# One half-precision row for the softmax shift, and two attention loops written out

## The chip, the cores and the metric

The kernel runs on one core of a Trainium2 chip. Its time is the device time of one execution in microseconds (us), taken several times; the median counts. One further execution was recorded by the profiler, and all rows of traces here are from that one. PE is TensorE (its weight loads are PEld), DVE is VectorE, ACT is ScalarE, POOL is GpSimd, SP is SyncE. L12 is line 12 of the kernel.

## The reference

A batch of 8 sequences of 100 tokens with 128 features attends to itself and then to 1444 context rows (16 heads of 8 features, softmax over the keys); later, after a feed-forward layer, it attends to the same context again (16 heads of 64 features) and goes through experts. What matters here:

```python
scores = jnp.einsum('bhse,bhte->bhst', q, k) * scale      # 3 attentions of this kind
p = jax.nn.softmax(scores, axis=-1)
o = jnp.einsum('bhst,bhte->bhse', p, v)
...
logits = jnp.einsum('...ihj,...khj->...hik', q, k) * scale # the second cross attention
logits = logits + neg_inf[..., None, :, :]
probs = jax.nn.softmax(logits, axis=-1)
```

A softmax does not change when the same number is subtracted from all scores of a row. The row's maximum is the usual one; a number near it does as well, as long as the exponentials stay in range.

## The kernel before, in words

Three phases hold attentions: self attention, cross attention 0 (the first over the context) and cross attention 1 (the second). Each has a block per engine; an engine runs its instructions in the order in which they are written, and engines meet at semaphores.

**The shift.** Scores are made transposed, keys on partitions, so the maximum of a row of scores can't be taken from them. PE therefore makes rough scores first, with queries on partitions (the "n" jobs, L831 and L1345). DVE takes the maximum of each (L990, L1530), and over the chunks of keys with the sign turned (L627). The negated maximum, in full precision, is then written as three half-precision parts whose sum it is: `float16_parts` does five DVE operations for it (L629 to L637), each waiting for the one before; in self attention `shift_parts` does (L183 to L187). PE turns the parts by a product with the identity (the "m" job, L835, L1349, L411), DVE copies the product out (L999, L1541, L532), and SP starts a DMA that puts it into three rows under the stacked queries (L700, L1272, L359). The keys have ones in those rows, so that the real score product (L871, and L1410 in cross attention 1) subtracts the maximum on its way. `SHIFT = 3` is the number of rows.

**Jobs beside the batch.** While PE works on batch b, it also does the jobs that prepare batch b + 1: transposes ("tr"), keys ("k"), values ("v"), rough scores ("n"), and last the turn of the shift ("m"), placed at the 22nd of 24 steps in cross attention 0. In cross attention 1 the heads go in two halves of 12 steps each, and there is an "m" job per half. A step is one tile of the keys: scores for half the heads or all of a unit, the exponential on ACT, and the product with the values two steps later. In cross attention 1 DVE also takes the low half of the probabilities (L1561) in each step, POOL adds them up (L1319), and once per batch POOL writes the additive mask of the next batch (L1300).

**The loops.** `run_sequences` (L596) writes batch 0 and batch 7 out and puts batches 1 to 6 into a loop of three rounds with two batches each, on PE, ACT and DVE, and on POOL in cross attention 1. SP has loops of its own (L719, L1284). In a loop, thresholds and addresses depend on the batch, so each engine computes them in registers.

Of the kernel before, what the change touches and what calls it, by code (L numbers as in the profile page):

```python
# [20 lines left out]
SHIFT = 3  # L21
# [158 lines left out]
def shift_parts(core, link, parts, psum, rest):  # L180

    nc = core.nc
    link(nc.vector.tensor_copy(parts[:, 0, :], psum))  # L183
    link(nc.vector.tensor_tensor(rest, psum, parts[:, 0, :], ALU.subtract))
    link(nc.vector.tensor_copy(parts[:, 1, :], rest))
    link(nc.vector.tensor_tensor(rest, rest, parts[:, 1, :], ALU.subtract))
    return nc.vector.tensor_copy(parts[:, 2, :], rest)  # L187


# [137 lines left out]
def self_attention_phase(core):  # L327
# [6 lines left out]
    with ExitStack() as own:  # L334
# [9 lines left out]
        negmax = sb("self_negmax", [S, G, HB * J])  # L344
        parts = sb("self_shift_parts", [S, 2, G, SHIFT, HB * J], F16)
        rest = sb("self_shift_rest", [S, G, HB * J])
        shift = sb("self_shift", [2 * SHIFT * HB * J, 2, 2, S], F16)

        with nc.Block() as block:
            @block.sync  # L350
            def _(sp):
# [3 lines left out]
                for c in range(2):  # L355
                    sp.wait_ge(sem("self_shift_ready"), c + 1)
                    for g in range(G):
                        row, o = 32 * g + STACK, SHIFT * HB * J * (g % 2)
                        sp.dma_start(blocks[row:row + SHIFT, HB * c:HB * c + HB, :, g * S:(g + 1) * S],  # L359
                                     shift[o:o + SHIFT * HB * J, c, g // 2, :]  # L360
                                     ).then_inc(sem(f"self_shift_loaded{c}"), 16)
# [18 lines left out]
            def _(pe):  # L380
# [26 lines left out]
                def turn_shift(c):  # L407

                    pe.wait_ge(sem("self_parts_ready"), c + 1)
                    for k in range(2):  # L410
                        ins = nc.tensor.matmul(ps[0:2 * SHIFT * HB * J, 6 + k, 0:S],  # L411
                                               parts[:, c, 2 * k:2 * k + 2, :, :].rearrange("s g r q -> s (g r q)"),
                                               core.ident4[:, 0, :], start=True, stop=True)
                    ins.then_inc(sem("self_shift_psum"), 1)
# [86 lines left out]
            def _(dve):  # L501
                link = chain(core, dve, "vector_steps")
# [20 lines left out]
                def parts_of(c):  # L523
                    dve.wait_ge(sem("self_max_ready"), J * HB * (c + 1))
                    link(nc.vector.tensor_scalar(negmax[:, :, :], mx[:, c, :, :, :].rearrange("s g b j -> s g (b j)"),
                                                 -1.0, None, ALU.mult))
                    shift_parts(core, link, parts[:, c, :, :, :].rearrange("s g r q -> s r g q"), negmax[:, :, :],
                                rest[:, :, :]).then_inc(sem("self_parts_ready"), 1)

                def store_shift(c):  # L530
                    dve.wait_ge(sem("self_shift_psum"), c + 1)
                    nc.vector.tensor_copy(shift[:, c, :, :], ps[0:2 * SHIFT * HB * J, 6:8, 0:S]  # L532
                                          ).then_inc(sem("self_shift_ready"), 1)
# [87 lines left out]


def float16_parts(core, dve, phase, n, mx, negmax, parts, rest, whole):


    nc, steps = core.nc, core.sem(phase + "_shift_steps")
    nc.vector.tensor_reduce(negmax, mx, AX_X, ALU.max, negate=True).then_inc(steps, 1)  # L627
    dve.wait_ge(steps, 5 * n + 1)
    nc.vector.tensor_copy(parts[0], whole).then_inc(steps, 1)  # L629
    dve.wait_ge(steps, 5 * n + 2)  # L630
# [1318 lines left out]
```

## Time and profile before

| | us |
|---|---|
| median of 3 runs (1359.92 to 1368.44) | 1363.25 |
| the profiled execution, its own time | 1366.53 |
| span of that execution, first to last instruction | 1364.8 |
| PE busy, share of the span | 1154.8, 85% |
| DVE busy | 964.3, 71% |
| ACT busy | 697.8, 51% |
| POOL busy | 487.3, 36% |
| mean of one L1561 on DVE (low half of the probabilities) | 1.181 |
| mean granted TensorE clock, share of full | 0.928 |

| stage | from | to |
|---|---|---|
| self attention, with its finish | 40 | 103 |
| cross attention 0, from its first score product | 143.7 | 459 |
| feed-forward layers | 470 | 565 |
| cross attention 1, from its first score product | 584.1 | 1230 |
| projection and experts | 1230 | 1365 |

The busy shares are means over stages with different limits. Idle time of an engine that doesn't end last costs nothing, so each wait has to be read in its stage. A row of the order of time gives the start, the busy time and what the engine did; in brackets how long it was idle before, and what ended that.

### The profile page before, as it was taken

The numbers are of one execution on the slowest core, as the hardware profiler recorded it, in microseconds if no ns is written. First come the engines' busy times: TensorE is split into PE (matmuls) and PEld (weight loads), VectorE is DVE, ScalarE is ACT, GpSimd is POOL, SyncE is SP. The second block draws the span as 40 slices with busy tenths as digits, with TensorE's granted clock in tenths as the row PEclk, the third lists the DMA queues.
The fourth block names the chain that finished last, engine by engine and source line by source line (L and its number), as shares of the span: only waits on it lengthen the run. The fifth ranks groups of instructions, "written<-read, shape, count | busy, mean of one in ns | idle before, by whom it ended". The sixth has DMA issues, their size and how long they took to land. (4 is left out here: it accounts for less than half of the span.)

```text
span 1364.8 us, 26622 instructions
## 1 busy us (share of the span) xinstructions
PE 1154.8 (85%) x9380; PEld 771.1 (57%) x9380; DVE 964.3 (71%) x2202; ACT 697.8 (51%) x914; POOL 487.3 (36%) x306
## 2 busy tenths in 40 slices
PE   2858788898889555589999998999999999989597
PEld 1543455565555344256666665666666667659354
DVE  5857556665466443877887887787877788858666
ACT  1222465566566422146665565666556565660386
POOL 6108122102210010044655555564555555580000
PEclk9987799999899887689999999999999999998699
DMA  6003212333112041010101001010010000002040
GB/s 116 3 2 89 73 43 60 88 86 87 33 41 75 2 83 31 1 27 2 27 1 27 1 2 28 1 27 1 2 28 1 1 1 2 1 1 64 1 158 13
DMA packets 68509, 45.35 MB, mean 33 GB/s; under 512 B 28476, under 2 KB 61716, under 8 KB 68252
## 3 DMA queue, kind: packets, MB, share of 16 engines
q1 hardware_dynamic: 66772, 42.99, 12.6%
q8 instruction: 84, 1.38, 0.4%
q10 hardware_dynamic: 1608, 0.62, 0.2%
q14 instruction: 45, 0.37, 0.1%
HBM read 29.25 MB, written 4.63 MB: 25 GB/s over the span
## 5 line engine op out<-in xcount | busy, mean ns | idle before, releaser
L1319 POOL TENSOR_TENSOR x_sums<-x_sums,x_probs 120x800 f32<-120x800 f32 (+1 forms) x176 | 337.4, 1917 | 242.9 <-DVE x_probs_low L1561 241.7
L1474 ACT ACTIVATE x_probs<-psum,x_boost 120x800 f32<-120x800 f32 (+1 forms) x192 | 178.0, 927 | 246.2 <-PE psum L1410 245.1
L1530 DVE CUSTOM_DVE_ANT_0 x_junk<-psum,x_masked 100x480 f16<-100x480 f32 (+1 forms) x384 | 248.6, 657 | 50.7 <-PE psum L1345 40.2
L1561 DVE TENSOR_TENSOR x_probs_low<-x_probs,x_probs_high 120x800 f16<-120x800 f32 (+1 forms) x192 | 226.7, 1181 | 18.6 <-ACT x_probs_high L1480 12.3
L947 ACT ACTIVATE x_probs<-psum 120x800 f32<-120x800 f32 (+1 forms) x192 | 156.7, 837 | 123.6 <-PE psum L871 115.8
L990 DVE TENSOR_REDUCE x_max<-psum 128x1 f32<-128x480 f32 (+1 forms) x312 | 179.3, 649 | 28.9 <-PE psum L831 26.3
L1480 ACT ACTIVATE x_probs_high<-x_probs 120x800 f16<-120x800 f32 (+1 forms) x192 | 167.1, 870 | 6.6
L1345 PE MATMUL psum<-x_context_high,x_queries_high 128*100 128x480 f16 (+1 forms) x384 | 146.0, 385 | 10.7 <-DVE x_max L1530 9.9
L1374 PE MATMUL psum<-x_probs_high,x_values_high 120*128 120x400 f16 (+1 forms) x384 | 129.2, 337 | 1.8 <-DVE x_probs_low L1561 1.8
L1374 PE MATMUL psum<-x_probs_low,x_values_high 120*128 120x400 f16 (+1 forms) x384 | 128.0, 333 | 0.0
L1374 PE MATMUL psum<-x_probs_high,x_values_low 120*128 120x400 f16 (+1 forms) x384 | 127.9, 333 | 0.0
L831 PE MATMUL psum<-x_keys_high,x_queries_blocks 128*128 128x480 f16 (+1 forms) x312 | 109.5, 385 | 4.7 <-DVEq L987 2.5
L871 PE MATMUL psum<-x_queries,x_keys 99*120 99x400 f16 (+1 forms) x384 | 98.9, 345 | 16.7 <-issue 7.5
L1407 PE MATMUL psum<-x_queries_high,x_context_high 128*120 128x400 f16 (+1 forms) x384 | 98.2, 337 | 8.7 <-issue 4.7
L1410 PE MATMUL psum<-x_select,x_masked 103*120 103x400 f16 (+1 forms) x384 | 98.6, 338 | 0.0
L1407 PE MATMUL psum<-x_queries_high,x_context_low 128*120 128x400 f16 (+1 forms) x384 | 98.2, 338 | 0.0
L753 POOL TENSOR_TENSOR x_queries<-x_queries_rows,group_mask 96x400 f16<-96x400 f16 x32 | 26.3, 850 | 201.3 <-PE psum L871 200.2
L1407 PE MATMUL psum<-x_queries_low,x_context_high 128*120 128x400 f16 (+1 forms) x384 | 97.6, 336 | 0.0
L168 PE MATMUL psum<-identity,normalised 100*128 100x100 f32 x48 | 9.5, 380 | 95.7 <-DVEq L1177 31.6
L854 PE MATMUL psum<-x_probs,x_values 120*32 120x100 f32 (+1 forms) x3072 | 87.0, 254 | 0.1
L854 PEld LDWEIGHTS psum<-x_probs,x_values 120*32 120x32 f32 (+1 forms) x3072 | 65.6, 110 | 23.3 <-issue 13.3
L1345 PEld LDWEIGHTS psum<-x_context_high,x_queries_high 128*100 128x100 f16 x384 | 47.9, 125 | 52.8 <-DVE x_max L1530 26.1
(233 smaller groups left out, 1762.8 us busy)
## 6 DMA issues: line engine op xcount, KB each, us to landing
context<-in_ctx SPq DMA_DIRECT2D x16, 480.0 KB
x_keys<-x_keys_high SPq DMA_DIRECT2D x64, 90.2 KB, 2.1
x_expert<-in_L_ffn_w SPq DMA_DIRECT2D x16, 256.0 KB, 5.5
expert_parts<-x_expert_halves SPq DMA_DIRECT2D x8, 512.0 KB, 5.9
expert_weights<-expert_parts SPq DMA_DIRECT2D x8, 512.0 KB, 5.4
context<-in_ctx SPq DMA_DIRECT2D x16, 242.0 KB
x_keys<-x_keys_low SPq DMA_DIRECT2D x32, 90.2 KB, 2.1
router_weight_rows<-router_rows SPq DMA_DIRECT2D x1, 2400.0 KB, 11.8
```

The source lines that it names most:

```text
L831: ins = nc.tensor.matmul(bank[:, 0:w], qbd[:, u, 128 * a:128 * a + 128], khigh[:, u, o:o + w], start=True, stop=True)
L854: ins = nc.tensor.matmul(ps[32 * g:32 * g + 32, ACC, j * S:(j + 1) * S], values[0:ROWS[t], u, t, G * j + g:G * j + g + 2, :].rearrange("p ...
L947: nc.scalar.activation(probs[0:ROWS[t], s % RING, :, :], ps[0:ROWS[t], 2 * half:2 * half + 2, 0:G * S], ACT.Exp, scale=SCALE0).then_inc(se ...
L990: nc.vector.tensor_reduce(mx[:, a, c:c + 1], bank[:, 0:w], AX_X, ALU.max).then_inc(free, 1)
L1319: ins = pool.tensor_tensor(dst, dst, src, ALU.add)
L1345: ins = nc.tensor.matmul(bank[0:S, 0:w], qhigh[:, unit, a * S:(a + 1) * S], chigh[:, u, o:o + w], start=True, stop=True)
L1374: ins = nc.tensor.matmul(ps[:, ACC + c, 0:HALF], left[0:ROWS[t], u, t, :], right[0:ROWS[t], v % HALF_RING, c * HALF:(c + 1) * HALF], start ...
L1407: nc.tensor.matmul(ps[0:r, 2 * (s % 2) + c, 0:HALF], left[:, u, o:o + r], right[:, unit, HALF * c:HALF * (c + 1)], start=(k == 0), stop=False)
L1474: nc.scalar.activation(halves(probs[0:r, s % RING, :], HALF), ps[0:r, 2 * (s % 2):2 * (s % 2) + 2, 0:HALF], ACT.Exp, bias=boost[0:r, 0:1], ...
L1480: nc.scalar.activation(phigh[0:r, s % HALF_RING, :], probs[0:r, s % RING, :], ACT.Copy).then_inc(sem("x1_probs_high_ready"), 1)
L1530: nc.vector.tensor_tensor_reduce(junk[:, scratch, 0:w], bank[0:S, 0:w], masked[0:S, u, o:o + w], 1.0, -3.0e38, ALU.add, ALU.max, mx[:, a, ...
L1561: nc.vector.tensor_tensor(plow[0:r, s % HALF_RING, :], probs[0:r, s % RING, :], phigh[0:r, s % HALF_RING, :], ALU.subtract).then_inc(sem(" ...
```

## The change

The shift becomes the negated maximum rounded once to half precision: `SHIFT = 1`, the reduction writes half precision at once, and both functions that made parts are gone. The rest of each chain stays: turn, copy, DMA, now for a third of the rows. The loops are written out: `run_sequences` emits eight batches one after another with constants, and so do SP's two loops.

```diff
-SHIFT = 3
+SHIFT = 1
...
-def run_sequences(eng, emit):
+def run_sequences(emit):
-    emit(0, 0, True, False)
-    with eng.Fori(0, NB // 2 - 1) as i:
-        for k in range(2):
-            emit(2 * i + k + 1, (k + 1) % 2, False, False)
-    emit(NB - 1, 1, False, True)
+    for b in range(NB):
+        emit(b, b % 2, b == 0, b == NB - 1)
...
# self attention, vector
                 def parts_of(c):
                     dve.wait_ge(sem("self_max_ready"), J * HB * (c + 1))
-                    link(nc.vector.tensor_scalar(negmax[:, :, :], mx[:, c, :, :, :].rearrange("s g b j -> s g (b j)"),
-                                                 -1.0, None, ALU.mult))
-                    shift_parts(core, link, parts[:, c, :, :, :].rearrange("s g r q -> s r g q"), negmax[:, :, :],
-                                rest[:, :, :]).then_inc(sem("self_parts_ready"), 1)
+                    nc.vector.tensor_scalar(negmax[:, c, :], mx[:, c, :, :, :].rearrange("s g b j -> s (g b j)"),
+                                            -1.0, None, ALU.mult).then_inc(sem("self_negmax_ready"), 1)
...
# cross attention 0, sync
-                with sp.Fori(0, NB // 2 - 2) as i:
-                    for k in range(2):
-                        stack_keys(2 * i + k + 1, (k + 1) % 2)
-                        load_context(2 * i + k + 3, (k + 1) % 2)
-                        store_expert(2 * i + k)
-                        load_expert(2 * i + k + 1)
-                        shift_rows(2 * i + k + 1, (k + 1) % 2)
...
+                for n in range(1, NB - 2):
+                    stack_keys(n, n % 2)
+                    load_context(n + 2, n % 2)
+                    store_expert(n - 1)
+                    load_expert(n)
+                    shift_rows(n, n % 2)
...
# cross attention 0, tensor (cross attention 1 likewise)
                     elif kind == "m":
-                        pe.wait_ge(sem("x0_parts_ready"), n + 1)
-                        ins = nc.tensor.matmul(bank[0:SHIFT * QB, 0:128],
-                                               parts[:, :, :].rearrange("p r a -> p (r a)"),
-                                               core.ident16[:, :], start=True, stop=True)
+                        pe.wait_ge(sem("x0_negmax_ready"), n + 1)
+                        ins = nc.tensor.matmul(bank[0:QB, 0:128], negmax[:, :], core.ident16[:, :],
+                                               start=True, stop=True)
...
# cross attention 0, vector (cross attention 1 likewise)
                         if k == last_n:
                             dve.wait_ge(free, turn + 2)
-                            float16_parts(core, dve, "x0", n, mx[:, :, :], negmax[:, :],
-                                          [parts[:, r, :] for r in range(SHIFT)], rest[:, :], negmax[:, :]
-                                          ).then_inc(sem("x0_parts_ready"), 1)
+                            nc.vector.tensor_reduce(negmax[:, :], mx[:, :, :], AX_X, ALU.max, negate=True
+                                                    ).then_inc(sem("x0_negmax_ready"), 1)
...
# each engine, both cross attentions
-                run_sequences(pe, sequence)
+                run_sequences(sequence)
```

The instructions of DVE in cross attention 0 between the last maximum (`x_max`) and the copy of the turned shift (`x_shift`); `x_negmax` is the negated maximum. Before, in the loop:

```order
L990 TENSOR_REDUCE x_max<-psum 128x1 [waits x0_side_ready]
L627 TENSOR_REDUCE x_negmax<-x_max 128x13 [waits x0_side_free1]
L629 CAST x_shift_parts<-x_negmax 128x13 [waits x0_shift_steps]
L631 TENSOR_TENSOR x_shift_rest<-x_negmax,x_shift_parts 128x13 [waits x0_shift_steps]
L633 CAST x_shift_parts<-x_shift_rest 128x13 [waits x0_shift_steps]
L635 TENSOR_TENSOR x_shift_rest<-x_shift_rest,x_shift_parts 128x13 [waits x0_shift_steps]
L637 CAST x_shift_parts<-x_shift_rest 128x13 [waits x0_shift_steps]
L978 REGISTER_ALU
L998 REGISTER_ALU [waits x0_side_ready]
L999 CAST x_shift<-psum 39x128 [waits x0_shift_loaded]
```

Now:

```order
L942 TENSOR_REDUCE x_max<-psum 128x1 [waits x0_low_ready,x0_side_ready]
L945 TENSOR_REDUCE x_negmax<-x_max 128x13 [waits x0_side_free1]
L950 CAST x_shift<-psum 13x128 [waits x0_shift_loaded,x0_side_ready]
```

Five operations and the register arithmetic are gone, and the copy takes 13 partitions instead of 39.

The instructions of PE at the end of a batch of cross attention 0, from the turn of the shift to the first scores of the next batch. Before, at the loop's end (rows of the loop's body; after the branch PE goes back to its first row, a score product as well):

```order
L835 MATMUL psum<-identity_half,x_shift_parts 39x128 [waits x0_parts_ready,x0_side_free2]
L869 REGISTER_ALU
L871 MATMUL psum<-x_queries,x_keys 120x400 [waits x0_probs_ready]
...
L854 MATMUL psum<-x_probs,x_values 32x100 [waits x0_probs_ready]
L854 MATMUL psum<-x_probs,x_values 32x100 x7
L601 REGISTER_ALU
L601 COMPARE_AND_BRANCH
```

Now:

```order
L788 MATMUL psum<-identity_half,x_negmax 13x128 [waits x0_negmax_ready,x0_side_free2]
L823 MATMUL psum<-x_queries,x_keys 120x400 [waits x0_probs_ready]
...
L806 MATMUL psum<-x_probs,x_values 32x100 [waits x0_probs_ready]
L806 MATMUL psum<-x_probs,x_values 32x100 x7
L823 MATMUL psum<-x_queries,x_keys 121x400 [waits x0_stacks_ready,x0_probs_ready,x0_keys_loaded,x0_shift_loaded]
```

The branch and the register instructions are gone; the order of the products, and what they wait for, is the same.

## Rows read from the trace of the kernel before

**Rows 1.** Windows, one batch of cross attention 0 each, batches 1 to 6.
```profile
core 0: us, PE busy (x) PEld busy (x) DVE busy (x) ACT busy (x) POOL busy (x), PEclk, DMA share, GB/s
186.13:228.17 42.04, 37.89 (x514) 23.08 (x515) 25.79 (x49) 25.24 (x37) 9.50 (x8) 0.96 0.26 71
228.17:271.31 43.14, 36.20 (x515) 22.40 (x515) 25.78 (x49) 24.95 (x37) 11.53 (x11) 0.98 0.26 70
271.31:312.60 41.29, 38.25 (x514) 24.40 (x515) 25.78 (x49) 24.95 (x37) 6.97 (x5) 0.94 0.28 72
312.60:355.66 43.06, 36.23 (x514) 22.41 (x515) 25.78 (x49) 24.95 (x37) 11.62 (x10) 0.99 0.26 69
355.66:397.40 41.74, 38.75 (x515) 24.64 (x515) 25.78 (x49) 24.95 (x37) 6.97 (x6) 0.93 0.21 54
397.40:437.91 40.51, 36.19 (x515) 22.39 (x515) 25.78 (x49) 24.95 (x37) 7.67 (x6) 1.00 0.22 61
```

**Rows 2.** Windows, one batch of cross attention 1 each, batches 1 to 6.
```profile
665.21:744.21 79.00, 76.40 (x462) 52.94 (x463) 66.86 (x147) 49.46 (x63) 45.27 (x25) 1.00 0.06 13
744.21:827.21 83.00, 78.03 (x463) 53.67 (x463) 66.58 (x148) 49.89 (x63) 46.34 (x26) 0.98 0.06 15
827.21:908.48 81.27, 76.55 (x463) 52.99 (x463) 65.25 (x146) 48.91 (x62) 44.03 (x25) 1.00 0.04 10
908.48:991.74 83.26, 78.03 (x463) 53.80 (x463) 66.92 (x148) 49.92 (x63) 46.59 (x26) 0.98 0.07 16
991.74:1072.37 80.63, 78.07 (x463) 54.09 (x463) 64.99 (x146) 49.04 (x62) 43.76 (x25) 0.98 0.03 8
1072.37:1153.21 80.84, 78.03 (x462) 53.78 (x463) 65.27 (x147) 49.14 (x63) 45.15 (x25) 0.98 0.00 1
```

**Rows 3.** Order of time, PE, first score product of batches 5, 7, 3 and 6.
```profile
355.66 0.59 PE L871 MATMUL psum<-x_queries,x_keys 99*121 99x400 f16 x1 [3.68 <-issue]
...
437.91 0.38 PE L871 MATMUL psum<-x_queries,x_keys 99*121 99x400 f16 x1 [1.17 <-DMA x_queries<-x_shift]
...
827.21 0.38 PE L1407 MATMUL psum<-x_queries_high,x_context_high 128*121 128x400 f16 x1 [2.23 <-issue]
...
1072.37 0.38 PE L1407 MATMUL psum<-x_queries_high,x_context_high 128*121 128x400 f16 x1 [0.36 <-DMA x_select<-x_shift]
```

**Rows 4.** Who waited for L637 (us, times), and PE's first turn in attention 1.
```profile
  PE psum L835: 14.0, 8
  PE psum L1349: 10.2, 8
...
581.51 0.24 PE L1349 MATMUL psum<-identity_heads,x_shift_parts 100*24 100x100 f16 x1 [4.16 <-DVE x_shift_parts L637]
```

**Rows 5.** Order of time, DVE, first and last operation on the parts, steady state.
```profile
348.93 0.18 DVE L629 CAST x_shift_parts<-x_negmax 128x13 f16<-128x13 f32 x1
...
349.77 0.17 DVE L637 CAST x_shift_parts<-x_shift_rest 128x13 f16<-128x13 f32 x1
```

**Rows 6.** The same at the start of cross attention 0, with PE's turn.
```profile
136.54 0.48 DVE L629 CAST x_shift_parts<-x_negmax 128x13 f16<-128x13 f32 x1
...
140.36 0.18 DVE L637 CAST x_shift_parts<-x_shift_rest 128x13 f16<-128x13 f32 x1
...
140.69 0.27 PE L835 MATMUL psum<-identity_half,x_shift_parts 128*39 128x128 f16 x1 [7.15 <-DVE x_shift_parts L637]
```

**Rows 7.** Order of time, DVE, self attention: first part, and the next maxima.
```profile
54.70 0.20 DVE L183 CAST self_shift_parts<-self_negmax 100x64 f16<-100x64 f32 x1
...
55.79 2.01 DVE L538 TENSOR_REDUCE self_max<-psum 100x4 f32<-100x400 f32 x4
```

**Rows 8.** Order of time, third step of batch 2 of cross attention 1.
```profile
752.09 2.11 DVE L1561 TENSOR_TENSOR x_probs_low<-x_probs,x_probs_high 121x800 f16<-121x800 f32 x1
...
754.83 0.41 PE L1345 MATMUL psum<-x_context_high,x_queries_high 128*100 128x480 f16 x1 [0.73 <-DVE x_max L1530]
```

**Rows 9.** The page's DMA queues: packets, MB, share of 16 engines.
```profile
q8 instruction: 84, 1.38, 0.4%
```

More of the change, by code:

```diff
@@ L343, in self_attention_phase @@
         mx = sb("self_max", [S, 2, G, HB, J])
[L344 to L347, printed above, removed]
+        negmax = sb("self_negmax", [S, 2, G * HB * J], F16)
+        shift = sb("self_shift", [G * HB * J, 2, S], F16)
         with nc.Block() as block:
@@ L979, in job @@
                     if kind == "k":
-                        if a == 0 and (not isinstance(n, int) or n):
+                        if a == 0 and n:
                             dve.wait_ge(sem("x0_keys_loaded"), 16 * J * 3 * n)
@@ L1281, in batch @@
                     shift_rows(b + 1, 0)
-                batch(0, 0)
-                with sp.Fori(0, NB // 2 - 2) as i:
-                    for k in range(2):
-                        batch(2 * i + k + 1, (k + 1) % 2)
-                batch(NB - 3, 1)
+                for b in range(NB - 2):
+                    batch(b, b % 2)
                 shift_rows(NB - 2, 1)
@@ L1347, in job @@
                     elif kind == "m":
-                        pe.wait_ge(sem("x1_parts_ready"), 2 * n + unit + 1)
-                        ins = nc.tensor.matmul(bank[0:SHIFT * UNIT, 0:S], parts[:, :, :].rearrange("s r h -> s (r h)"),
-                                               core.ident4[:, 0, :], start=True, stop=True)
+                        pe.wait_ge(sem("x1_negmax_ready"), 2 * n + unit + 1)
+                        ins = nc.tensor.matmul(bank[0:UNIT, 0:S], negmax[:, :], core.ident4[:, 0, :],
+                                               start=True, stop=True)
                     else:
@@ L1534, in job @@
                             dve.wait_ge(free, turn + 2)
-                            float16_parts(core, dve, "x1", 2 * n + unit, mx[:, :, :], negmax[:, :],
-                                          [parts[:, r, :] for r in range(SHIFT)], rest[:, :], negmax[:, :]
-                                          ).then_inc(sem("x1_parts_ready"), 1)
+                            nc.vector.tensor_reduce(negmax[:, :], mx[:, :, :], AX_X, ALU.max, negate=True
+                                                    ).then_inc(sem("x1_negmax_ready"), 1)
                     elif kind == "m":
-                        if not isinstance(n, int) or n or unit:
+                        if n or unit:
                             dve.wait_ge(sem("x1_shift_loaded"), 16 * (2 * n + unit))
-                        nc.vector.tensor_copy(shift[:, :], bank[0:SHIFT * UNIT, 0:S]
+                        nc.vector.tensor_copy(shift[:, :], bank[0:UNIT, 0:S]
                                               ).then_inc(sem("x1_shift_ready"), 1)
```

70 lines of the change are left out of this document (18 added, 52 removed).

## The prediction

> **What bounds the kernel now.** I read the page first: TensorE is busy 85% of the span, and its slices stand at 8 and 9 through both cross attentions. The chain that ended last reaches back only into the projection and the experts, so it says nothing of the two loops. I therefore cut the trace into batches, from the first score product of one batch to that of the next [rows 1, 2]. In both cross attentions PE is busy for 36 to 39 of some 41 us and for 76 to 78 of some 81 us per batch, VectorE for 25.8 and 65 to 67, ScalarE and POOL for less. So PE ends last, and what counts is every stretch in which PE waits, plus the time in which its granted clock is at the lower of its two levels (1.2 instead of 2.4 GHz). PE's waits, in order of size, are the loops' back edges [rows 3], the wait for the shift's parts [rows 4], and the start of each attention [rows 6, 7].
>
> In front of its first score product after a back edge PE sat idle for 3.68 us for "issue", that is, for nothing that the profile shows [rows 3]. At a batch boundary that is written out straight it waits 1.17 us, for the DMA that brings the shift [rows 3].
>
> **1. Back edges, first cross attention.** Batches are numbered 0 to 7; the loop holds 1 to 6 and branches back after 2 and after 4. Batch 6 begins and ends without a back edge and lasts 40.51 us at a clock of 1.00. Batches 2 to 5 last 43.14 + 41.29 + 43.06 + 41.74 = 169.23 us, against 4 x 40.51 = 162.04 [rows 1]. The two edges thus cost 7.2 us: the idle time itself, and a slower clock after it (0.94 and 0.93 in batches 3 and 5 [rows 1]). All of it lies on PE, so all of it goes. Batch 1 lasts 42.04 without an edge; I leave its extra 1.5 us where it is and keep it for the lower end.
>
> The Trainium skill (Advanced Engine Details and Errata, Control Flow Timing) gives a compare-and-branch about 108 ns; by it the four edges would be worth 0.4 us in all. The trace disagrees, with 3.68 us for one.
>
> **2. Back edges, second cross attention.** The reference batch is again 6, whose end is straight: 80.84 us. Batches 2 to 5 take 83.00 + 81.27 + 83.26 + 80.63 = 328.16, against 323.36: 4.8 us [rows 2]. But batch 1 lasts only 79.00. The difference is in its third step: in batches 2, 4 and 6 a VectorE subtraction takes 2.11 us there (the mean of its kind on the page is 1.18) while POOL writes the mask, PE then waits 0.73 us for VectorE [rows 8], and the clock falls for a moment (0.98 against 1.00 [rows 2]). In batches 1, 3 and 5 VectorE reaches that point some tenths later and is spared. The tenths have no cause in the data flow that I can see; in the straight program I expect all six middle batches to look like batch 6, so batch 1 loses 1.84. Net 4.8 - 1.8 = 3.0 us.
>
> **3. The shift in the steady state.** Per shift, one negated maximum (about 0.2 us) stays and five VectorE operations of 0.17 us go; with their starts 0.21 apart that is 1.0 us, from 348.93 to the end of the last at 349.94 [rows 5]. PE waits for that last part each time. Over eight shifts of the first attention the waits are 14.0 us [rows 4]; less 7.15 for the first one [rows 6], seven of 0.98 remain. The 1.0 us removed covers each, but 0.1 us of each wait is the weight load that has to be there anyway: 7 x 0.88 = 6.1 us. In the second attention the waits are 10.2 us over eight, less 4.16 at the start [rows 4], so seven of 0.86; less the load, 7 x 0.78 = 5.5 us. The other eight shifts of that attention are at a step where PE comes late and waits for nothing; there I cost the edit at nothing, hidden by PE's own products. If that cover were gone they would be worth 1.0 each.
>
> Is the gain given back at the next wait? After the product that turns the shift come VectorE's copy, the DMA, and then the next batch's first scores, for which PE waits 1.17 us in the first attention [rows 3]. Both that chain and PE's remaining work begin at the product, so both move earlier together: the 1.17 us stays, and nothing of the 6.1 is lost. The DMA now carries 13 rows, not 39. I find no row for so small a transfer; between no gain and the whole wait of 1.17 us, eight times, I take none: only the number of rows changes, not the steps that they go through.
>
> **4. Starts.** At the start of the first cross attention PE has nothing to do until the shift is there. There the same five operations stretch from 136.54 to 140.54, because POOL is at the expert's halves meanwhile; PE waits 7.15 us [rows 6]. All of it is on the path: 4.0 us. At the start of the second they have no such neighbour, and PE waits 4.16 [rows 4]: 1.0 us. In self attention VectorE's maxima are the pace, and the parts of the first half stand between two of them, from 54.70 to 55.79 [rows 7]: 1.1 us. The second half's are hidden behind PE's score products: 0.
>
> **5. Register arithmetic.** In the loops, thresholds and addresses are computed on each engine; written out, they are constants. At the boundary from batch 5 to 6 of the second attention PE idles for 0.36 us [rows 3]; the row names the shift's DMA, but the thresholds are computed there too. Batch 6, my reference, already ends without it, so only the end of batch 0 gains: between 0 and 0.4 us, and I take 0.4. Inside batches PE mostly issues ahead of the array. Bounds: 0, and 0.36 for each of 12 loop batches, 4.3 us. I take 1.0, near the lower end, since inside a batch products already issued cover them and at the boundary nothing does.
>
> The other edits: one row instead of three under the keys changes no product's columns: 0. SP's and POOL's loops become straight; SP is ahead of what it feeds: 0. Code is longer, but the code that PE runs is fetched while it runs already: 84 packets and 1.38 MB by the instruction queue [rows 9], for 18,760 products and loads.
>
> **Sum.** 7.2 + 3.0 + 6.1 + 5.5 + 4.0 + 1.0 + 1.1 + 0.4 + 1.0 = 29.3 us. The profiled execution took 1366.5 us and would become 1337.2. It stands 3.3 us above the median of the runs, 1363.25; the same gain from there gives **1334 us**.
>
> **Rivals.**
> - *A, as summed*: 1334. Chance 0.52.
> - *B, the clash with POOL goes everywhere.* If the straight program's phases spare VectorE as in batch 1, the six middle batches of the second attention take 79.00, not 80.84: 11.0 us more, and batch 1 of the first attention may lose its 1.5. That gives 1322. For it: half of the batches do so now, and VectorE comes 1 us earlier out of each shift. Against: the clash is tied to work that VectorE does only after waiting. Chance 0.18.
> - *C, the shift's wait is replaced by another.* PE reaches the turning product and finds VectorE behind with the last maxima, or the bank not free. The terms 6.1 and 5.5 vanish: 1345.5. Against: the negated maximum is there before 348.93, and the product is issued only at 350 [rows 5]. Chance 0.12.
> - *D, the edges come back.* A back edge also let VectorE, POOL and the DMAs catch up (batch 5 of the second attention is the shortest of its four [rows 2]). Without the pause their lateness could show as waits. It is also what a branch that costs nothing would give, if the idle time had another cause. 7.2 and 4.8 vanish: 1346. Chance 0.10; C and D together, 1357.6, 0.04.
> - *E, slower.* Straight code could make PE wait at each new block of instructions. After a back edge the second attention shows 2.23 us of idle time for "issue" [rows 3]. Of the 84 blocks [rows 9] some 60 fall to the batches; 2.2 us for each is 132 us, so 1466. It decides from 29.3 / 60 = 0.5 us a block. Against: the blocks are fetched in the loops too, and batch 6 of the first attention holds only 40.51 - 36.19 = 4.3 us without a product [rows 1]. Chance 0.04. The Trainium skill (Runtime: NRT & Kernel Launch, Instruction fetch mechanics) says the opposite of E, that a sequential stream is fetched ahead and a taken branch breaks it; rows 9 and the 3.68 us agree with it.
>
> **Numbers.** A measurement of this kernel tells about 1% from no change, so faster means below 1349.6 us and slower above 1376.9. A to D are faster (0.92), C with D is within (0.04), E is slower (0.04); I put 0.93, 0.04, 0.03. The range runs from just below B to just above D, 1321 to 1347, which leaves out 0.08 and the tails.
>
> **What the profile after should show.** No idle time for "issue" before a batch's first scores; middle batches of 39.5 and 79.9 us; PE's wait for the negated maximum below 0.2 us in the steady state; the first scores of the first cross attention about 5 us earlier, at 138.5. I would be wrong if the third step of the second attention's batches stalled for longer than 0.73 us, if the clock's mean fell below 0.98 in the middle batches, or if the wait for the shift's DMA grew beyond 1.2 us.

## The result

| | before | after |
|---|---|---|
| median of four runs | 1363.75 us (1359.92 to 1368.44) | 1322.15 us (1320.16 to 1326.88) |
| profiled execution | 1366.53 us, span 1364.8 | 1321.42 us, span 1319.3 |
| mean granted clock of PE | 0.928 | 0.934 |

The change makes the kernel faster: ratio 0.9687, 95% interval 0.966 to 0.9713. The gain is 41.6 us between the medians and 45.5 us between the two spans. The forecast was 29.3. From here on every gain is one between traces, measured against 45.5. Most of the gap between 41.6 and 45.5 is a matter of which executions were profiled: that of before took 2.8 us more than its median, that of after 0.7 less.

The page of the changed kernel:

```profile
span 1319.3 us, 24260 instructions
## 1 busy us (share of the span) xinstructions
PE 1141.8 (87%) x9378; PEld 762.4 (58%) x9378; DVE 931.1 (71%) x2072; ACT 695.7 (53%) x914; POOL 480.9 (36%) x306
...
q8 instruction: 74, 1.21, 0.4%
...
L823 PE MATMUL psum<-x_queries,x_keys 97*120 97x400 f16 (+1 forms) x384 | 97.1, 340 | 7.3 <-DMA x_queries<-x_shift 7.3
L1353 PE MATMUL psum<-x_queries_high,x_context_high 128*120 128x400 f16 (+1 forms) x384 | 98.1, 337 | 2.1 <-DMA x_select<-x_shift 2.1
```

The score products of the two cross attentions (L823, L1353) now wait only for the DMA of the shift. The instruction queue moved less than before, 74 packets against 84 [rows 9], so the straight program is no larger a load for it. The count goes by PE's loops alone: it is 84 on the pages of all five traces in which PE has loops and 74 on all seven in which it has none.

Windows of the changed kernel, first cross attention, batches 0, 1 and 6 (columns as in [rows 1]):

```profile
137.90:178.10 40.20, 38.32 (x483) 23.63 (x483) 24.82 (x44) 24.95 (x36) 5.13 (x4) 0.90 0.28 74
178.10:216.72 38.62, 35.87 (x514) 22.04 (x515) 24.82 (x44) 24.94 (x37) 9.30 (x8) 1.00 0.28 77
...
371.13:409.73 38.60, 35.86 (x515) 22.02 (x515) 24.82 (x44) 24.95 (x37) 8.27 (x7) 1.00 0.22 59
```

Batches 1 to 6 all last 38.60 to 38.62 us at a clock of 1.00, where they took 40.51 to 43.14 before [rows 1]. The second cross attention, batches 1, 2, 5 and 6:

```profile
633.84:711.57 77.73, 75.99 (x463) 52.97 (x462) 63.63 (x136) 49.19 (x63) 44.45 (x25) 1.00 0.06 12
711.57:791.09 79.52, 77.67 (x464) 53.77 (x462) 63.52 (x136) 49.20 (x63) 44.48 (x25) 0.98 0.05 12
...
948.37:1029.61 81.24, 79.49 (x463) 54.28 (x462) 63.44 (x136) 49.20 (x63) 44.45 (x25) 0.96 0.05 12
1029.61:1107.35 77.74, 76.00 (x464) 52.96 (x463) 63.60 (x136) 49.20 (x63) 44.48 (x25) 1.00 0.01 1
```

The batches do the same work and still have three lengths, 77.7, 79.5 and 81.2. The columns to compare are the first and the clock: 1.00, 0.98 and 0.96. PE's busy time grows by 1.7 us from level to level, VectorE's, ScalarE's and POOL's does not. This is the clock, which falls for a moment to its lower level; I call that a dip, and it comes back below.

The first turn of the changed kernel, and who waits before and behind it over all eight:

```profile
135.13 0.26 PE L788 MATMUL psum<-identity_half,x_negmax 128*13 128x128 f16 x1 [3.12 <-DVE x_negmax L945]
137.90 0.90 PE L823 MATMUL psum<-x_queries,x_keys 97*121 97x400 f16 x2 [2.51 <-DMA x_queries<-x_shift]
...
  DVE x_negmax L945: 3.1, 1
...
  DVE x_shift L950: 3.2, 8
```

PE waits 3.1 us for the negated maximum once, at the start; the seven steady waits of about 1 us [rows 4] are gone.

**Where the 45.5 us lie**, by the times of first score products in the two traces:

| stretch | before | after | gain | forecast |
|---|---|---|---|---|
| to the first scores of cross attention 0 | 143.7 | 137.9 | 5.8 | 5.1 |
| its batches 0 to 6 | 294.2 | 271.8 | 22.4 | 13.8 |
| its batch 7, and up to the first scores of cross attention 1 | 146.2 | 145.3 | 0.9 | 1.0 |
| batches 0 to 6 of cross attention 1 | 569.1 | 552.3 | 16.8 | 9.4 |
| the rest | 211.6 | 212.0 | -0.4 | 0 |

The forecast column splits the sum's 1.0 for registers evenly between the two attentions. Both stages with loops gave more than the sum had. For the experiments I cut each batch further, into its 24 steps, by the starts of PE's score products: a step is the time from one group of scores to the next. They are counted from 1. In the first attention the turn of the shift lies in step 22 and the boundary in step 24; in the second they are steps 11 and 24, and the third step is the one of [rows 8].

### The profile page after: what moved, and what is told of

Same layout as the page of the kernel before. It is cut to its first block and busy times, and to the rows that moved or that the text cites. A ratio compares the mean times of both kernels' runs of the same rounds, so it can differ in the third digit from the quotient of the medians.

```text
span 1319.3 us, 24260 instructions
## 1 busy us (share of the span) xinstructions
PE 1141.8 (87%) x9378; PEld 762.4 (58%) x9378; DVE 931.1 (71%) x2072; ACT 695.7 (53%) x914; POOL 480.9 (36%) x306
## 5 line engine op out<-in xcount | busy, mean ns | idle before, releaser
L1506 DVE TENSOR_TENSOR x_probs_low<-x_probs,x_probs_high 120x800 f16<-120x800 f32 (+1 forms) x192 | 218.5, 1138 | 26.1 <-ACT x_probs_high L1426 22.8
L823 PE MATMUL psum<-x_queries,x_keys 97*120 97x400 f16 (+1 forms) x384 | 97.1, 340 | 7.3 <-DMA x_queries<-x_shift 7.3
L1353 PE MATMUL psum<-x_queries_high,x_context_high 128*120 128x400 f16 (+1 forms) x384 | 98.1, 337 | 2.1 <-DMA x_select<-x_shift 2.1
L1356 PE MATMUL psum<-x_select,x_masked 101*120 101x400 f16 (+1 forms) x384 | 98.9, 339 | 0.0
L1353 PE MATMUL psum<-x_queries_high,x_context_low 128*120 128x400 f16 (+1 forms) x384 | 98.2, 338 | 0.0
L1353 PE MATMUL psum<-x_queries_low,x_context_high 128*120 128x400 f16 (+1 forms) x384 | 97.8, 337 | 0.0
```

What stands on the lines that cost most here:

```text
L1353: nc.tensor.matmul(ps[0:r, 2 * (s % 2) + c, 0:HALF], left[:, u, o:o + r], right[:, unit, HALF * c:HALF * (c + 1)], start=(k == 0), stop=False)
L1506: nc.vector.tensor_tensor(plow[0:r, s % HALF_RING, :], probs[0:r, s % RING, :], phigh[0:r, s % HALF_RING, :], ALU.subtract).then_inc(sem(" ...
```

## The experiments

Ratios are to the kernel before, run on the same chip.

### Loops alone, shift alone

```diff
-    emit(0, 0, True, False)
-    with eng.Fori(0, NB // 2 - 1) as i:
-        for k in range(2):
-            emit(2 * i + k + 1, (k + 1) % 2, False, False)
-    emit(NB - 1, 1, False, True)
+    for b in range(NB):
+        emit(b, b % 2, b == 0, b == NB - 1)
```

The first kernel makes this edit, and the same in SP's two loops, and keeps the shift of three parts.

> The loops written out, the three parts kept. Theory (the two halves of the change add up): the edges give back 7.2 us in cross attention 0 and 4.8 in cross attention 1, register arithmetic and the clock after the edges a few more, so about 1345 us; PE's waits for the last part stay at 0.97 and 0.8 to 0.9 us, and the batch boundaries of cross attention 0 keep their wait of 1.2 us if the number of rows sets it, or fall to 0.7 if register arithmetic did. Rival (the edges come back as waits): 1355 or more.

Measured: 1348.31 us, ratio 0.9875 (0.9845 to 0.9906). Its windows, batches 1 to 3 of the first attention and 1, 3 and 6 of the second:

```profile
183.69:224.01 40.32, 36.18 (x515) 22.04 (x515) 25.69 (x49) 24.94 (x37) 9.20 (x8) 1.00 0.27 74
224.01:264.05 40.04, 35.93 (x515) 22.04 (x515) 25.70 (x49) 24.94 (x37) 9.40 (x9) 1.00 0.27 74
264.05:304.33 40.28, 37.34 (x514) 23.43 (x514) 25.70 (x49) 24.94 (x37) 9.18 (x7) 0.96 0.27 74
649.07:728.04 78.97, 76.27 (x462) 52.89 (x462) 67.06 (x147) 49.44 (x63) 44.41 (x25) 1.00 0.05 12
807.05:887.66 80.61, 77.95 (x462) 53.58 (x462) 66.99 (x147) 49.35 (x63) 44.40 (x25) 0.98 0.05 12
1045.58:1127.88 82.30, 79.61 (x462) 54.47 (x463) 67.04 (x147) 49.40 (x63) 44.41 (x25) 0.96 0.00 1
```

Expected were 1345 us, and the rival, 1355 or more, is out. Batches 2 and 3 of the first attention fall from 43.14 and 41.29 to 40.0 and 40.3, and all batches of the second that the clock leaves alone last 78.96 to 79.01. The six middle batches together gain 11.2 and 9.2 us in this trace, where the edges had been put at 7.2 and 3.0 net. One caution: this profiled execution took 1340.81 us, 7.5 below the median, at a mean clock of 0.940, where the kernel's other executions have 0.928 to 0.930. So the lengths of its undisturbed steps can be used; its total, and the 11.2 and 9.2, hold the luck of its clock.

The second kernel has the shift of one part and keeps the loops (the edit above, backwards, in the changed kernel).

> The loops kept, the shift rounded once. Theory: the shift alone is worth the rest, about 20 us: 5.1 at the first score product of cross attention 0, 7 waits of about 1.0 in each cross attention, 1.0 at the start of cross attention 1; 1340 us, with idle times of 3.7 and 2.2 us for issue at the four edges unchanged. If the boundary of cross attention 0 is shorter than 1.2 us here too, the rows of the DMA are the reason and not the registers. Rival (the parts are hidden behind the edges or replaced): 1350 or more.

Measured: 1347.19 us, ratio 0.9838 (0.9783 to 0.9894); the interval is wide because one of the four executions took 1335.10. Expected were 1340, so this missed by 7. PE's first scores of batches 2 and 3 of the first attention, in order of time, the second behind a back edge:

```profile
218.58 0.55 PE L832 MATMUL psum<-x_queries,x_keys 97*121 97x400 f16 x2 [1.06 <-POOL x_queries L715]
...
260.51 0.55 PE L832 MATMUL psum<-x_queries,x_keys 97*121 97x400 f16 x2 [3.64 <-DMA x_queries<-x_shift]
```

The 3.64 us of idle time at the edge are the 3.68 of [rows 3] again, though the row now names the DMA: at a back edge the releaser's name is no guide. At the edges of the second attention the idle time is 1.26 and 1.19 us here, for 2.23 and 2.50 before.

The miss can be read from the steps. In batches 0 to 6 of the second attention this kernel has nine dips of the clock where before had four, some 8 us more, and the third step takes 5.76 or 5.77 us in all six middle batches, so the stage gains only 1.2 us although each turn of the shift is 0.9 shorter. The wait for the shift's DMA at a boundary without an edge, 1.17 to 1.45 before, is 0.94 to 1.08 with straight loops alone, 1.04 to 1.06 ahead of batches 2, 4 and 6 with one part alone, and 0.67 to 0.70 with both: neither the rows nor the registers account for it alone.

The product of the two ratios is 0.9715, for 0.9687 (0.966 to 0.9713) of the full change. Within the experiments' own intervals that agrees: the medians of the two halves add up, though with different numbers of dips.

### Whose back edge it is

Before, with only PE's loops straight; and before, with all but PE's straight:

```diff
-                run_sequences(pe, sequence)
+                run_straight(sequence)
```

> The kernel before with the loops written out on PE alone. Theory (only PE's own edges cost): all of what e1 gains, 1345 us. Rival (the other engines' register arithmetic and edges lie on the path, through the probabilities and the shift): about half of it, 1352.

> The kernel before with the loops written out on all engines but PE. Theory (only PE's own edges cost): within 3 us of before, idle times for issue at PE's edges unchanged. Rival: 1352, and shorter boundaries and steps in which PE waits for ACT or DVE.

Measured: 1349.45 us, 0.9885 (0.9854 to 0.9916), with PE's straight, against 1363.21 us, 0.9974 (0.9949 to 0.9998), with all others straight. The first lies between theory and rival in microseconds, but within 1.2 us of the kernel with all loops straight; the second is as the theory had it. The score products of the first attention on the two pages, and batch 2 of it, which ends in a back edge where PE has loops:

```profile
L877 PE MATMUL psum<-x_queries,x_keys 99*120 99x400 f16 (+1 forms) x384 | 98.1, 342 | 10.1 <-DMA x_queries<-x_shift 10.1
...
225.39:265.69 40.30, 36.04 (x515) 22.04 (x515) 25.69 (x49) 24.93 (x37) 9.31 (x8) 1.00 0.29 74
```

```profile
L871 PE MATMUL psum<-x_queries,x_keys 99*120 99x400 f16 (+1 forms) x384 | 98.2, 343 | 15.9 <-POOL x_queries L753 8.4
...
224.90:267.46 42.56, 36.09 (x514) 22.39 (x515) 25.78 (x49) 24.94 (x37) 11.49 (x10) 0.99 0.26 70
```

The first fence is of the kernel with only PE straight, the second of the one with PE's loops left. Nearly the whole gain of the loops is that of PE's own, edges and registers together. The steps also show the register arithmetic that the edges had hidden. In the middle batches of the first attention, step 16 takes 2.07 us or a little more wherever PE has its loop and 1.90 wherever it is straight, and in batch 0, outside the loop, 1.90 in every kernel. Step 2 takes 4.18 with all loops, 4.25 with only PE straight and 3.99 with all but PE straight; there it is the other engines' loops that count.

What PE does at an edge can be read from the instruction queue. The DMA view of the kernel before for the idle time ahead of batch 5, 351.98 to 355.66:

```profile
q8 instruction: 1, 0.02, 1.9%
```

This packet of 16 KB starts at 352.7, 0.7 us into the idle time, and takes 1.1 us. At all ten edges of the first attention in the five traces with PE loops one starts 0.4 to 0.9 us after PE fell idle. With the ten packets more over four edges this fits that PE fetches the start of the loop's code again and waits for it. No experiment separates the fetch from the branch, so of the cause this much is argued; that the edge is PE's own is shown.

### One operation instead of six, and one row instead of three

The changed kernel with the five operations on the parts put back in both cross attentions; only the first part is turned, so one row is carried and the others are work without use:

```diff
-nc.vector.tensor_reduce(negmax[:, :], mx[:, :, :], AX_X, ALU.max, negate=True
+float16_parts(core, dve, "x0", n, mx[:, :, :], negmax[:, :],
+              [parts[:, r, :] for r in range(3)], rest[:, :], negmax[:, :]
```

> The changed kernel with the five VectorE operations on the parts kept in both cross attentions, but only the first part turned and carried as one row. Theory (the chain's length is what counts): the wait for the part is back, 0.9 us in each batch of both and 4 us at the first start, 1.0 at the second, so 1322 + 18 = 1340 us; the boundaries of cross attention 0 stay as short as in the changed kernel if rows matter there. Rival (rows matter most): 1330 or less.

The opposite: straight loops, three rows carried, the second and third zero (so the shift has one part here too), written by one operation (self attention keeps its three parts):

```diff
-    dve.wait_ge(steps, 5 * n + 1)
-    nc.vector.tensor_copy(parts[0], whole).then_inc(steps, 1)
-    ...
+    return core.nc.vector.tensor_reduce(parts[0], mx, AX_X, ALU.max, negate=True)
```

> The changed kernel with three rows turned, copied and carried by the DMA in both cross attentions, the second and third zero there, with one VectorE operation; self attention keeps its three parts. Theory: 3.5 us longer in cross attention 0 (seven boundaries of 0.5), 1.1 in self attention, nothing in cross attention 1: 1327 us. Rival (registers made the boundary long, not rows): boundaries of 0.7 us as in the changed kernel, 1323.

Measured: 1335.7 us, 0.9769 (0.9744 to 0.9795), with five operations and one row, for 1340 expected; 1326.62 us, 0.9716 (0.9696 to 0.9736), with one operation and three rows, for 1327. The first kernel's total flatters it: its second attention has three dips where the changed kernel has five, and batch 0 of its first attention is spared the changed kernel's 1.6 us of them. Its first scores come at 144.75, 6.9 us later than in the changed kernel; the five operations take 3.6 of that, and the other 3.3 had passed before them, which stays unexplained. The steps of undisturbed batches make a table of two by two (us; all four have straight loops):

| | three rows, five operations | one row, five | three rows, one | one row, one (after) |
|---|---|---|---|---|
| first attention: step of the turn | 2.45 | 2.45 | 1.42 | 1.40 |
| its boundary | 2.27 to 2.41 | 2.00 | 2.28 | 2.00 |
| second attention: step of the turn | 4.19 | 4.19 | 3.25 | 3.24 |
| its boundary | 2.65 | 2.44 | 2.42 | 2.42 |

The five operations cost 1.04 and 0.94 us per turn. In the first attention the rows cost 0.28 to 0.4 us per boundary, which I had put at nothing. Their wait can be read on PE's first scores of a batch, in order of time, of the kernels with three rows and five operations, three rows and one, one row and five:

```profile
344.27 0.55 PE L862 MATMUL psum<-x_queries,x_keys 99*121 99x400 f16 x2 [0.97 <-DMA x_queries<-x_shift]
```

```profile
336.26 0.55 PE L857 MATMUL psum<-x_queries,x_keys 99*121 99x400 f16 x2 [0.96 <-DMA x_queries<-x_shift]
```

```profile
303.38 0.55 PE L842 MATMUL psum<-x_queries,x_keys 97*121 97x400 f16 x2 [0.68 <-DMA x_queries<-x_shift]
```

The wait goes by the rows, 0.97 or 0.68, and not by the operations. The same row of the changed kernel says 0.67. In the second attention the turn in step 11 lies half a batch ahead of the boundary, and the boundary is 0.2 us shorter as soon as either the rows or the operations are cut; I have no further reading of that.

### The start of the first attention

In the sum the five operations were worth 4.0 us there, because POOL was at the expert's halves. The kernel before, with POOL held until the parts are ready:

```diff
+                pool.wait_ge(sem("x0_parts_ready"), 1)
                 split_expert(0)
```

> The kernel before with POOL's first split of expert weights held until the first shift's parts are made. Theory (POOL's work stretched the five operations from 1.0 to 4.0 us): the parts are ready 3 us sooner and the first score product of cross attention 0 comes at 140.7, 3 us faster in all, 1360. Rival (VectorE is slow there for a reason of its own): no change.

Measured: 1362.07 us, 0.9966 (0.9949 to 0.9983). VectorE in order of time, of this kernel:

```profile
137.01 0.23 DVE L629 CAST x_shift_parts<-x_negmax 128x13 f16<-128x13 f32 x1
137.28 0.17 DVE L631 TENSOR_TENSOR x_shift_rest<-x_negmax,x_shift_parts 128x13 f32<-128x13 f32 x1
137.49 0.17 DVE L633 CAST x_shift_parts<-x_shift_rest 128x13 f16<-128x13 f32 x1
137.69 0.17 DVE L635 TENSOR_TENSOR x_shift_rest<-x_shift_rest,x_shift_parts 128x13 f32<-128x13 f32 x1
137.90 0.18 DVE L637 CAST x_shift_parts<-x_shift_rest 128x13 f16<-128x13 f32 x1
```

and of the kernel before, between the first and last rows of [rows 6], with POOL's two beside them:

```profile
137.06 1.06 DVE L631 TENSOR_TENSOR x_shift_rest<-x_negmax,x_shift_parts 128x13 f32<-128x13 f32 x1
138.36 1.97 DVE L635 TENSOR_TENSOR x_shift_rest<-x_shift_rest,x_shift_parts 128x13 f32<-128x13 f32 x1
...
137.05 1.04 POOL L778 CAST x_expert_halves<-x_expert 128x1024 f16<-128x1024 f32 x1
138.17 2.13 POOL L780 TENSOR_TENSOR x_expert_halves<-x_expert,x_expert_halves 128x1024 f16<-128x1024 f32 x1
```

The two subtractions of 13 columns last as long as POOL's operation beside them, 1.06 and 1.97 us instead of 0.17. Without POOL all five are through in 1.1 us instead of 4.0, and the first scores come at 141.22 instead of 143.68. This is the mechanism that the sum rested on. In the changed kernel the single reduction ends at 134.98 and POOL's first operation on the expert starts at 135.55. Not every pair of operations meets in this way: that reduction takes 0.20 us beside POOL's work on the queries, no longer than in the steady state.

### The clash of the third step

In the second attention VectorE's subtraction of 800 columns meets POOL's writing of the mask. In the kernel before, batches 1 and 2 show both ways in which that ends (the subtraction of batch 2 is in [rows 8], 752.09 and 2.11 us):

```profile
673.33 0.98 DVE L1561 TENSOR_TENSOR x_probs_low<-x_probs,x_probs_high 121x800 f16<-121x800 f32 x1
673.33 2.25 POOL L1300 TENSOR_SCALAR x_masked<-x_mask_raw 100x1444 f16<-100x1444 uint8 x1
...
751.97 1.40 POOL L1300 TENSOR_SCALAR x_masked<-x_mask_raw 100x1444 f16<-100x1444 uint8 x1
```

Where POOL starts 0.12 us ahead, VectorE's operation is the long one; where both start together, it is POOL's, and PE doesn't notice. Batches 3 and 5 are like 1, batches 4 and 6 like 2. The changed kernel with the mask written one step earlier:

```diff
-                        if s == 1 and not last:
+                        if s == 0 and not last:
```

> The changed kernel with POOL's mask of the next batch written before the first sum of a batch, not after it. Theory (the clash of VectorE's subtraction with POOL's mask makes PE wait in the third step): that subtraction falls from 2.05 to 1.0 us, the third step from 5.63 to 4.8, seven times 0.8, and fewer drops of the clock: about 1314 us. Rival (POOL clashes with whatever VectorE does then): the same time, with another operation at 2 us.

Measured: **1313.66 us** (1312.91 to 1315.98), ratio 0.9616 (0.9597 to 0.9636). It beats both kernels. The clash in batch 1 of the changed kernel, in order of time:

```profile
641.67 2.05 DVE L1506 TENSOR_TENSOR x_probs_low<-x_probs,x_probs_high 121x800 f16<-121x800 f32 x1
...
644.35 0.41 PE L1291 MATMUL psum<-x_context_high,x_queries_high 128*100 128x480 f16 x1 [0.67 <-DVE x_max L1476]
...
641.49 1.40 POOL L1246 TENSOR_SCALAR x_masked<-x_mask_raw 100x1444 f16<-100x1444 uint8 x1
```

With the mask earlier, batch 2, and the windows of batches 2 and 3:

```profile
718.56 0.98 DVE L1506 TENSOR_TENSOR x_probs_low<-x_probs,x_probs_high 121x800 f16<-121x800 f32 x1
...
715.25 1.39 POOL L1246 TENSOR_SCALAR x_masked<-x_mask_raw 100x1444 f16<-100x1444 uint8 x1
...
710.57:787.46 76.89, 75.79 (x463) 52.95 (x462) 62.56 (x136) 49.18 (x63) 44.42 (x25) 1.00 0.06 13
787.46:866.17 78.71, 77.61 (x463) 53.52 (x462) 62.59 (x136) 49.18 (x63) 44.41 (x25) 0.98 0.06 12
```

The subtraction takes 0.98 us instead of 2.05, PE's wait is gone, and the third step falls to 4.79 in all six middle batches, from 5.63 (5.74 in batch 2). In the changed kernel VectorE is held in every middle batch, with POOL's mask 0.08 to 0.19 us ahead each time; it was in three of six before. No dip of the clock follows the third step any more, but five follow the stall of step 15, where I had expected fewer dips. So batches 0 to 6 gain 6.4 us between the two traces, of which the third steps are 6.2 (6 x 0.84, and 1.18 in batch 0): the dips have moved, not gone. The medians differ by 8.5.

### Do the clock's dips repeat?

In the second attention a step after a short stall takes 3.02 us, or else 4.69. In the latter case the record of the clock shows it at the lower of its two levels (1.2 instead of 2.4 GHz) for 3.4 us. This happens after the third step or after step 15. Batch 6 of the second attention, my reference [rows 2], is such a case: its fourth step took 4.70. I ran the changed kernel and the kernel before once more, unaltered.

> The changed kernel once more, for a second trace. Theory (the dips of the clock to its lower level, about 1.7 us each, fall on a stalled step or pass it by chance of phase): the steps without a dip repeat to 0.05 us, and the dips stand in other batches than 0, 2, 4 and 5, at the third or fifteenth step; about 1321 us. Rival (they belong to a batch's data flow): in the same batches as before.

> The kernel before once more, for a second trace. Theory (chance of phase): the step in which PE stalls by 0.87 us more is again in batches 2, 4 and 6 of cross attention 1, since code order sets it, but the dips need not be: one or more of the three missing, or one more at the fifteenth step; between 1358 and 1369 us. Rival: steps and dips as in the first trace.

Windows of the second trace of the changed kernel, batches 2 and 5 of the second attention, then of the second trace of before, batch 1 of the first attention and batch 6 of the second:

```profile
712.08:791.60 79.52, 77.66 (x464) 53.83 (x462) 63.51 (x136) 49.21 (x63) 44.43 (x25) 0.98 0.05 12
948.89:1030.12 81.23, 79.49 (x463) 54.24 (x462) 63.43 (x136) 49.22 (x63) 44.44 (x25) 0.96 0.05 11
```

```profile
182.33:223.15 40.82, 36.21 (x515) 22.41 (x515) 25.80 (x49) 24.95 (x37) 9.40 (x8) 1.00 0.27 73
...
1067.61:1148.45 80.84, 78.03 (x462) 53.83 (x462) 65.29 (x147) 49.15 (x63) 45.14 (x25) 0.98 0.00 1
```

The changed kernel (1321.8 us) shows the same five dips in the same batches of the second attention, and batch lengths equal to 0.01 us: 79.52 and 81.23 for 79.52 and 81.24. My expectation of dips that fall by chance was wrong for it. The kernel before (1361.76 us) keeps its three dips of the third steps, but gains one in batch 5 of the second attention, as expected, and in the first attention the dip leaves batch 1 (40.82 us for 42.04) and appears in batch 4. And the kernel with straight loops and three parts had executions that differ by 7.5 us at different mean clocks. So some dips are fixed by the program's timing and some are not; what decides is open.

## Why the prediction was right in its mechanism and short in its size

The sign, and forecast A's account of where the time goes, held. Its size didn't: 1322.15 us against 1334, 12 us short between medians and 16 between the traces. That is just inside the range of 1321 to 1347, and this was luck: the lower end was set by rival B's 1322, and B's mechanism did not come. The terms that were sized wrong are the second, third and fifth.

**Term 1, back edges of the first attention (7.2).** The steps at the two edges give 6.8: boundaries of 5.12 and 5.00 instead of 2.50, and 0.64 and 1.08 more in the two steps behind them. The term was right. Left out were the dips in batches 0 and 1: I left batch 1's extra 1.5 us where it was. Before had about 3.6 us of dips in batches 0 and 1, the changed kernel has 1.6 (batch 0 at 40.20 us and a clock of 0.90): a gain of 2.0. It is not firmly the change's, since in the second trace of before the dips of batches 0 and 1 are gone (40.31 and 40.82) and batch 4 has one.

**Term 2, back edges of the second attention (4.8, less 1.8).** Here the step "the reference batch is again 6" failed. Batch 6 contains a dip of 1.67 us and the clash. Batches 3 and 5, behind the edges, were spared both, 2.5 us each, and that hid 5.1 us of the edges' cost. By their steps the edges cost 2.14 + 2.41 at the boundaries and 2.30 + 1.65 behind them, 8.5 us. VectorE is held in all six middle batches, as forecast; the third steps alone cost 2.0 for it, while the 1.8 of the sum was batch 1's, stall and dip together. The forecast's reason was wrong: in batch 1 VectorE did reach that point 0.24 us later in its step than in batch 2, but POOL's mask came 0.36 later, so that both started at 673.33 and POOL was the one to wait. Seeing every middle batch as batch 6 also gave each a dip, six in all; the changed kernel has four there. With batch 0 it has five, the kernel before had four: that one more, and three steps longer by 0.11 to 0.15, cost 2.0 between the traces.

**Term 3, the shift in the steady state (6.1 + 5.5).** The mechanism was right: [rows 4] was the wait, it went, and no other took its place. The turns gave 7 x 1.05 = 7.4 and 6.6 us. The step that failed is the deduction of 0.1 us for the weight load. In the changed kernel, in batch 3, that load runs at 291.37 while the products before it last until 291.46, so it costs PE nothing. The second miss is the rows: "between no gain and the whole wait I take none" should have been 0.28 to 0.4, of the 1.17 us that were there: from the kernel with straight loops and three parts to the changed one, the seven boundaries of the first attention shorten by 2.3 us, and those of the second by 1.6 (rows or operations). The argument that only the number of rows changes was no reason for zero.

**Term 4, starts (4.0 + 1.0 + 1.1).** First scores at 137.90, for 138.5 forecast. The operations gave 4.03; self attention, whose first output leaves 1.28 us earlier, and the steps behind it 1.53; the way from the turn to the scores 0.22. The start of the second attention gave 0.9.

**Term 5, registers (0.4 + 1.0).** This was far too small. From the kernel before to the one with straight loops and three parts, the seven boundaries of the first attention shorten by 1.7 us beyond the edges, and inside each of the six loop batches 0.37 us goes (steps 2, 5 and 16, less 0.08 in step 4), 2.2 in all: 3.9. In the second attention the boundaries gave 1.2 in the same comparison, the first steps of batch 0 gave 0.9 and the other steps 1.8, all but 0.3 of it with the loops. That these parts go with the loops is shown; that they are register arithmetic is argued. The upper bound of 0.36 for each batch was in fact too low, with 0.6 in each loop batch of the first attention, since it looked at PE's wait at one boundary alone. "Products already issued cover them" is refuted by step 16, 2.07 with PE's loop and 1.90 without.

The terms as measured, stretch by stretch of the table above: 5.8; then edges, dips, turns, rows and registers, 6.8 + 2.0 + 7.4 + 2.3 + 3.9 = 22.4; 0.9; then edges, third steps, turns, boundaries (1.6 + 1.2), batch 0, other steps and dips, 8.5 - 2.0 + 6.6 + 2.8 + 0.9 + 1.8 - 2.0 = 16.6; -0.4. That is 45.3 of 45.5. The split comes from one trace of each kernel, and the two terms of dips are the least certain.

**Rivals.** B had the time and not the cause: VectorE is not spared, the third step takes 5.63 us or more in every middle batch, and sparing it is worth a further 6.2 us by the steps and 8.5 in the medians, as the earlier mask shows. C, another wait in the shift's place: refuted, the turn of the first attention fell by all of 1.05. D, edges that come back: refuted by the kernel with straight loops. E, stalls of straight code: batches 1 to 6 of the first attention have one length, 38.6, with 2.7 us without a product.

By the Trainium skill's figure for a compare-and-branch (Advanced Engine Details and Errata, Control Flow Timing) the prediction had worked out an estimate of 0.4 us in all for the four edges. The steps disagree, with 6.8 + 8.5 on PE. For SyncE, VectorE, ScalarE and POOL together the kernel with all loops straight but PE's shows 0.3%, at the border of nothing.

**What should have shown.** There was to be no idle time for "issue" before a batch's first scores, and there is none. Middle batches were to last 39.5 and 79.9 us; they last 38.6 and 78.9 in the mean. The steady wait for the negated maximum is gone. Of my three signs of error, the stall of the third step stayed below its bound (0.67 us) and the DMA wait shrank to 0.67, but the third sign did show: the clock's mean fell to 0.96 in one middle batch, by two dips.

## What to carry to other kernels

On the engine that ends last, a taken back edge is a wait of its own, with a slower clock behind it, and the loop, by its register arithmetic as far as I can tell, adds tenths in each pass; on the four engines with slack the two together were worth 0.3% here. When a batch serves as the reference for its neighbours, first look at whether it holds a dip of the clock or a clash that they don't: cut it into steps and compare step by step. Where a short chain of small operations stands between a wait's two ends, each of its operations counts in full, the rows of its DMA count for something, and so does a large operation of a neighbouring engine that starts just ahead of one of them.

## What was not expected of the hardware

- A VectorE subtraction of 13 columns lasted 1.06 and 1.97 us, as long as the POOL operation that ran beside it, and 0.17 with POOL idle. One of 800 columns took 2.05 us when POOL's mask had started 0.18 us ahead of it, and 0.98 when the two started together; then the mask took 2.25 us for 1.40.
- The shift's DMA of 39 rows held PE 0.3 us longer than that of 13 (0.97 against 0.68).
- A dip of PE's clock costs the step behind a stall 1.67 us, in 3.4 us at the lower level. Which stalls are followed by one was the same in two traces of the changed kernel and not in two of the kernel before.
- At a back edge PE was idle for 3.4 to 3.9 us in the first attention, in all five traces with PE loops, where a boundary without one shows 0.8 to 1.9; in the second for 2.0 to 2.5, and 1.2 with one part. In the profile the wait is put down to "issue" in one kernel and to a DMA in another. In the first attention an instruction packet of 16 KB starts 0.4 to 0.9 us after PE falls idle there.
